# Group statistics from piece statistics sent through memory, in place of two matrix products a step

**Trace summary.** The page is one execution under the profiler, slowest core; times in us unless marked ns, Lnnn a source line. Parts: engine busy times, 40 slices in busy tenths (PEclk is TensorE's granted clock), DMA queues, the critical chain, the costliest instruction groups (busy, mean ns, idle before and its releaser), DMA issues.

```text
span 1663.4 us, 31382 instructions
## 1 busy us (share of the span) xinstructions
PE 1619.2 (97%) x13233; PEld 1132.4 (68%) x13233; DVE 1506.4 (91%) x2000; ACT 961.5 (58%) x1151; POOL 178.7 (11%) x181
## 2 busy tenths in 40 slices
PE   5999999999989999999999999999999999999997
PEld 4999999999985555555555555555555555555554
DVE  7888788999999999999999999999999999999984
ACT  4677677777776555555455455455455455555542
POOL 1333333335330000000000000000000000000000
PEclk9999999999998999999999999999999999999999
DMA  9799999999874554554554454455454455454443
GB/s 267 239 309 322 281 262 283 302 296 287 235 241 158 190 212 167 186 186 157 177 212 180 176 195 157 171 204 193 166 204 158 159 202 207 157 203 169 157 156 116
DMA packets 128000, 345.06 MB, mean 207 GB/s; under 512 B 20058, under 2 KB 86514, under 8 KB 127858
## 3 DMA queue, kind: packets, MB, share of 16 engines
q1 hardware_dynamic: 127858, 343.04, 61.5%
HBM read 239.97 MB, written 103.04 MB: 206 GB/s over the span
## 4 chain that ended last, share of the span: by engine, by line
PE 93%; DVE 3%; DMA 2%; ACT 1%; issue 1%; POOLq 0%; SPq 0%; POOL 0%; DVEq 0%
PE banks L1277 69%; PE banks L572 14%; PE banks L550 10%; DVE high L837 1%; DMA high<-band_vectors 1%; DMA low<-in_x_chunks 1%; DVE bn L792 0%; DVE low L986 0%; PE banks L527 0%; PE banks L532 0%; ACT high L662 0%; POOLq L118 0%; DMA high<-in_L_conv_dwk 0%; DVE mid L1399 0%; DVE high L1405 0%
## 5 line engine op out<-in xcount | busy, mean ns | idle before, releaser
L1277 PE MATMUL banks<-high,low 128*128 128x392 f16 x6912 | 1148.7, 328 | 2.1 <-ACT high L671 2.1
L1277 PEld LDWEIGHTS banks<-high,low 128*128 128x128 f16 x6912 | 669.4, 97 | 481.1 <-issue 4.4
L1332 ACT ACTIVATE high<-high,bias,scale 128x784 f32<-128x784 f32 (+2 forms) x130 | 137.2, 1106 | 393.8 <-DVE high L1469 393.8
L572 PE MATMUL banks<-high 120*128 120x168 f16 (+3 forms) x4608 | 308.6, 220 | 10.6 <-ACT high L671 5.1
L572 PEld LDWEIGHTS banks<-high 120*128 120x128 f16 (+1 forms) x4608 | 302.7, 98 | 14.2 <-ACT high L671 5.5
L837 DVE TENSOR_TENSOR high<-banks,high 120x1024 f16<-120x1024 f32 x192 | 234.2, 1220 | 31.5 <-ACT high L662 30.9
L662 ACT CAST high<-banks 120x1024 f16<-120x1024 f32 x192 | 194.1, 1011 | 106.8 <-PE banks L550 106.6
L1292 ACT CAST high<-high 128x1680 f16<-128x1680 f32 (+1 forms) x128 | 159.0, 1242 | 107.1 <-DVE high L1405 87.3
L550 PE MATMUL banks<-turn,mid 128*120 128x128 f32 (+1 forms) x1536 | 212.4, 283 | 6.3 <-DVE high L837 3.0
L1423 DVE TENSOR_TENSOR high<-high 128x1680 f16<-128x1680 f32 (+1 forms) x128 | 187.2, 1463 | 0.0
L550 PEld LDWEIGHTS banks<-turn,mid 128*120 128x120 f32 (+1 forms) x1536 | 167.6, 138 | 9.1 <-DVE high L837 4.6
(11 more groups left out here) (114 smaller groups left out, 820.1 us busy)
## 6 DMA issues: line engine op xcount, KB each, us to landing
low<-in_x_chunks SPq DMA_DIRECT2D x64, 784.0 KB, 15.3
depthwise_out<-high SPq DMA_DIRECT2D x32, 1568.0 KB, 13.8
high<-depthwise_out SPq DMA_DIRECT2D x64, 784.0 KB, 7.4
high<-in_x SPq DMA_DIRECT2D x64, 784.0 KB, 8.6
out<-high SPq DMA_DIRECT2D x63, 784.0 KB, 4.3
high<-band_vectors SPq DMA_DIRECT2D x64, 450.0 KB, 8.1
low<-in_x SPq DMA_DIRECT2D x16, 1624.0 KB, 7.8
mid<-in_x SPq DMA_DIRECT2D x16, 1624.0 KB, 7.8
```

The lines of the kernel that those rows point to most:

```text
L572: last = nc.tensor.matmul(dst, D[s][0:size, zd, c, v, :], band[:, r0:r0 + y1 - y0, 0:SW], start=(v == 0 and j == 0), stop=(v == BLOCKS - 1 ...
L1277: last = nc.tensor.matmul(acc, wt[k][:, zw, ci, dx, c * P:(c + 1) * P], U[h][:, zx, ci, PLACE[k], :, 2 * dx:2 * dx + W], start=(n == 0), s ...
L1332: done = nc.scalar.activation(dst, src, ACT.Silu, bias=bias1[:, c:c + 1], scale=scale1[:, c:c + 1])
```

**Timings so far.**

| | us |
|---|---|
| three runs | 1662.03, 1663.63, 1666.23 |
| median | 1663.63 |
| profiled execution, its own time | 1665.15 |
| profiled execution, its span | 1663.4 |
| PE busy over the span | 1619.2 (97%) |
| DVE busy over the span | 1506.4 (91%) |
| ACT busy over the span | 961.5 (58%) |
| Pool busy over the span | 178.7 (11%) |
| one `bn_aggr` over 42 values (L799, DVE) | 0.334 |
| one square root (L677, ACT) | 0.203 |
| one `bn_stats` (L792, DVE) | 0.613 |
| the four small operations of the scale (L823 to L829, DVE), busy time | 0.14, 0.22, 0.15, 0.16 |

**Task.**

```python
def _gn(v, G=32, eps=1e-5):
    B_, C_, H_, W_ = v.shape
    g = v.reshape(B_, G, C_ // G, H_, W_)
    m = jnp.mean(g, axis=(2, 3, 4), keepdims=True)
    s = jnp.var(g, axis=(2, 3, 4), keepdims=True)
    return ((g - m) / jnp.sqrt(s + eps)).reshape(v.shape)

rep = _silu(_bn(_conv(x, w3, 1), g1, b1, m1, v1) + _bn(_conv(x, w1, 0), g2, b2, m2, v2))
y = rep + _conv(x, dw7, 3, groups=DIM) + _conv(x, dwk, K // 2, groups=DIM)
...
x = x + _L0_conv_ref(_gn(x), ...)
```

**Change tried.** For chunks 3 to 31 Pool stores the piece statistics of each partition (7 x 6 float32, 168 bytes) to memory and loads them back so that every partition holds those of all 8 channels of its group (336 float32, 1344 bytes). One `bn_aggr` over the 336 values then gives the mean and variance of the group. This is done a step later than before: the statistics of chunk n + 2 in parts 1 and 2 of step n, where those of chunk n + 3 were done in parts 4 to 7. Chunks 0 to 2 keep the products. In Pool's order the exchange for chunk n + 3 stands behind the normalising of chunk n + 2.

```diff
+        def share_stats(n):
+            pool.wait_ge(q_pieces, (n + 1) * PIECES)
+            pool.dma_start(bn_d[n], bn[n % 2][:].rearrange("p k v -> p (k v)")).then_inc(pieces_stored, 16)
+            pool.wait_ge(pieces_stored, 16 * (n - ON_ARRAY + 1))
+
+            pool.wait_ge(q_aggr, n)
+            src = bass.AP(bn_d.tensor, bn_d[n].offset, [[GROUP_STATS, B], [0, CC], [1, GROUP_STATS]])
+            pool.dma_start(group, src).then_inc(group_loaded, 16)
+
         def step(n, m, s, r, q):
             if has(n, CHUNKS - 3):
                 normalise(n + 2, s, (q + 2) % X_SLOTS)
+            if has(n, CHUNKS - 4):
+                share_stats(n + 3)
...
-                if has(n, CHUNKS - 4):
-                    if c == CC - 2:
-                        group_mean(n + 3)
-                    if c == CC - 1:
-                        group_var(n + 3)
...
+                if ON_ARRAY - 2 <= n <= CHUNKS - 3 and c == 2:
+                    group_std(n + 2)
                 take_conv(n, m, s, c)
...
-                if has(n, CHUNKS - 4) and c == CC - 1:
-                    group_std(n + 3)
...
+        def group_stats(n, s):
+            dve.wait_ge(group_loaded, 16 * (n - ON_ARRAY + 1))
+            nc.vector.bn_aggr(mv[:], group).then_inc(q_aggr, 1)
+            dve.wait_ge(q_aggr, n + 1)
+            wait(dve, st_stored[s], n // 2 * 16)
+            wait(dve, xp_ready, (n - 1) * STRIPS)
+            nc.vector.tensor_scalar(neg[s][:], mv[:, 0:1], -1.0, None, ALU.mult)
+            nc.vector.tensor_scalar(var[:], mv[:, 1:2], GN_EPS, 1.0 / (XS * XS), ALU.add, ALU.mult).then_inc(q_var, 1)
...
             for c in range(CC):
-                if has(n, CHUNKS - 4) and c == 5:
-                    stat_deviation(n + 3, m + 1 + s, 1 - s)
...
-                if has(n, CHUNKS - 4) and c == PIECES - EARLY:
-                    stat_pieces_done(n + 3)
                 if has(n, CHUNKS - 2) and c < BLOCKS:
                     take_low(n + 1, 1 - s, c)
                 if has(n, CHUNKS - 4):
                     if c < PIECES - EARLY:
                         stat_piece(r + (q + 3) // 4, (q + 3) % 4, EARLY + c)
-                    if c == PIECES - EARLY:
-                        stat_aggregate(1 - s)
-                    if c == CC - 1:
-                        stat_variance(n + 3)
+                if ON_ARRAY - 2 <= n <= CHUNKS - 3:
+                    if c == 1:
+                        group_stats(n + 2, s)
+                    if c == 2:
+                        stat_scale(n + 2, s)
...
-                if has(n, CHUNKS - 4) and c == CC - 1:
-                    stat_scale(n + 3, 1 - s)
```

More of the change, by code:

```diff
@@ L51 @@
 X_SLOTS = 4
+PIECES = 7
+GROUP_STATS = CC * PIECES * 6
+ON_ARRAY = 3
 ACC = 3
-PIECES = 7
 EARLY = 3
@@ L115, in build @@
     dw_d = nc.dram_tensor("depthwise_out", [C, CELLS, B, CELL], F32, kind="Internal").ap()
+    bn_d = nc.dram_tensor("piece_stats", [CHUNKS, P, PIECES * 6], F32, kind="Internal").ap()
     st_d = nc.dram_tensor("gn_stats", [B, C, 2], F32, kind="Internal").ap()
@@ L130, in build @@
         mem.stp = [sb(root, f"stp{h}", [P, CT, 2]) for h in range(2)]
-        mem.turn = sb(root, "turn", [P, N3])
+        mem.turn = sb(root, "turn", [P, 2 * P + GROUP_STATS])
         mem.low = sb(root, "low", [P, LOW_SIZE])
@@ L152, in build @@
         first = depthwise(nc, root, sb, sem, bank, pair, mem, weights, consts, dw7, dwk, xc, x3, vec_d, sc_d, dw_d,
-                          st_d)
+                          bn_d, st_d)
         second = dense(nc, root, sb, sem, bank, banks, mem, x3, dw_d, st_d, out3)
@@ L235, in wait, with depthwise @@
         eng.wait_ge(sem, value)
-def depthwise(nc, ctx, sb, sem, bank, pair, mem, weights, consts, dw7, dwk, xc, x3, vec_d, sc_d, dw_d, st_d):
+def depthwise(nc, ctx, sb, sem, bank, pair, mem, weights, consts, dw7, dwk, xc, x3, vec_d, sc_d, dw_d, bn_d,
+              st_d):
     T, A, GS = pair, [bank[0], bank[1], bank[6]], bank[7]
@@ L245, in depthwise @@
     stage = Stage()
-    gmat, perm = mem.turn[:, 0:P], mem.turn[:, P:2 * P]
+    gmat, perm, group = mem.turn[:, 0:P], mem.turn[:, P:2 * P], mem.turn[:, 2 * P:2 * P + GROUP_STATS]
     Xa = [view(mem.low, q * HW, [HW])[0] for q in range(X_SLOTS)]
@@ L318, in depthwise @@
     st_stored = [sem(f"st_stored{s}") for s in range(2)]
+    pieces_stored, group_loaded = sem("pieces_stored"), sem("group_stats_loaded")
     q_pieces, q_aggr, q_gmean = sem("bn_pieces"), sem("bn_aggr"), sem("group_mean")
@@ L587, in weight_sum @@
             pe.wait_ge(w_mag, j + 1)
-            pe.wait_ge(q_var, n + 3)
+            if j == 0:
+                pe.wait_ge(w_step, 1)
+            else:
+                pe.wait_ge(w_abs, j)
             for co in range(CT):
@@ L598, in weight_rows @@
             pe.wait_ge(w_diag, 2 * CT)
-            pe.wait_ge(q_var, n + 3)
+            if i == 0:
+                pe.wait_ge(w_abs, W_PARTS)
+            else:
+                pe.wait_ge(w_row, i)
             for co in range(CT):
@@ L628, in step @@
                 if is_step(n, 3) and c == 1:
-                    pe.wait_ge(q_var, 6)
+                    pe.wait_ge(q_var, ON_ARRAY)
                     pe.wait_ge(bn_loaded, 16 * 12)
@@ L788, in stat_piece @@
                 dve.wait_ge(xa_loaded[q][0], r * 16 + 16)
+                wait(dve, pieces_stored, 16 * (r * X_SLOTS + q - 2 - ON_ARRAY + 1))
             if k * size < NT < (k + 1) * size:
@@ L1138, in dense @@
         place(Uf, [KW, RUN])
-    small.append(mem.turn[:])
+    small.append(mem.turn[:, 0:N3])
     assert at <= HIGH_SIZE
```

**Predicted.** PE bounds the kernel before at 14.2 us a step; the change's 16.5 us chain then makes PE wait. 29 rounds of 2.3 us are 67 us, on 1663.6 about 1731 us, between 1660 and 1790.

**After the run.** The edit cost 10.9% of the run time.

The changed kernel takes 1844.49 us, the median of four runs (1840.9 to 1849.33), against 1664.93 us before in the same series: a ratio of 1.109, 95% interval [1.107, 1.112], or 180 us more. The profiled execution has a span of 1839.9 us against 1663.4.

The account below looks back on a forecast made before the run.

Parts of the forecast that it names:

- a chain that closes on itself once a step: Depthwise stage: statistics release normalising, Pool exchanges the next pieces behind it, DVE waits; longer than PE's work, 67 us lost.
- the size of the round: Chain from one aggregate to the next: 9.0 us of DVE and Pool work plus store and load, 16.5 us.
- aggregate's start to the end of the scale, on DVE: DVE's links: `bn_aggr` 0.9 us, two small operations 0.3, `take_low` 1.22, `bn_stats` 0.61, four scale operations 0.8.
- hand-over and Pool's normalising: Pool's link of the round, normalising a chunk before the next exchange: 5.1 us.
- store, to the load's issue: Pool's store of the piece statistics, beside SP's nearly always busy queue: estimated 3.2 us a round.
- load, to the next aggregate: Pool's load of 172 KB that DVE's next aggregate waits for: estimated 4.3 us a round.
- the fastest 1 KB store of the kernel before: Starting point for both transfers: it landed in 2.7 us; two such give a 14.4 us round, already over the step.
- the forecast's step of 14.2 us: PE's time from one group product to the next step's, 14.18 us; the round's excess was 2.3 us, 29 times.
- The aggregate: DVE's `bn_aggr` over 336 values, estimated at 0.9 us from 0.334 us for 42, a link of the round.
- the 58 products that PE no longer makes: PE saves about 0.14 us a product, two a step in 29 steps: 8 us, not seen behind the chain.
- three small operations: Small DVE operations that the change was said to remove; no time was given for them.
- The case for a faster kernel: Transfers land in under 2.5 us each, the chain hides behind PE: 1656 us; faster by over 0.3% had chance 0.15.

**Why the prediction was wrong.**

**The direction and the mechanism held.** The forecast was slower, 1731 us in a range of 1660 to 1790; measured are 1844 us. It named a chain that closes on itself once a step: aggregate, scale, normalising by Pool, store, load, aggregate. This is the main cause of the measured outcome. The round takes 20.3 us where a step took 14.5 on average; 28 such rounds lose 162 us, and the step that waits for the first exchange 11 us more, together 173 of the 175.7 us that the stage lost. With DVE no longer waiting for the load, but both transfers still running, the kernel took 1710 us, 134 us less; with the store alone off the chain 1768 us, 76 us less, as its shorter round says (17.7 us). From the 1710 us, an aggregate over 42 values in place of 336 took off another 32.5 us and leaving out the exchange 8.6 more; 6 us above the kernel before were left.

**The step that failed is the size of the round**, 16.5 us in the forecast, and in it above all the load, put at 4.3 us and measured at 6.85. Term by term:

| | forecast, us | measured, us |
|---|---|---|
| aggregate's start to the end of the scale, on DVE | 3.83 | 4.28 |
| hand-over and Pool's normalising | 5.1 | 5.22 |
| store, to the load's issue | 3.2 | 3.97 |
| load, to the next aggregate | 4.3 | 6.85 |
| round (the forecast's parts were rounded to 9.0) | 16.5 | 20.33 |

The load was 2.55 us short, two thirds of the miss. The forecast started from the fastest 1 KB store of the kernel before, 2.7 us, and added a little for the busy queue and for 172 KB. The bytes were the wrong reason: a load of 21 KB in its place landed after 6.2 us in the median, only 0.8 us of the mean went, and the kernel stayed at 1841 us. What counts is the moment. SP issues its bands, store and input, about 4 MB a step, in a bunch. In the changed kernel the loads, all issued beside them, landed after 4.4 to 8.3 us. The stores landed after 1.8 us when they went out 0.85 us or more ahead of the bunch (11 of 12), and after 5.6 to 8.0 us when two or three of SP's transfers were in flight (all 8). With the store taken off the chain, four loads of the full 172 KB went out while none of SP's was in flight, and landed after 2.7 to 3.5 us.

The Trainium skill, "DMA: Bandwidth & Descriptors", section "Anatomy of one DMA — SWDGE (gpsimd) path", fits a transfer issued by GpSimd as 2.0 us plus its bytes at 436 GB/s: as estimates, 2.05 us for the store and 2.4 us for the load. The transfers of a quiet moment agree roughly, the stores with 1.8 us and the four loads with 2.7 to 3.5; the changed kernel's loads with their median of 6.8 and fastest of 4.4 us do not, and here the measurement decides. The Trainium skill, same page, section "Issuing engines are not separate DMA queues", says that transfers of all engines run on the same 16 DMA engines and interleave there; the 5.6 to 8.0 us of the stores beside SP's transfers agree with that.

**Why 3.8 us weighed so much.** Only what a round has over the step costs time. By the forecast's step of 14.2 us, an error of a quarter in the round made the excess 6.15 instead of 2.3 us, 2.7 times as much. That step was a single undisturbed one; the average of 14.5 makes the excess 5.8 us, and would have made the forecast some 10 us lower, not better. The range went only to 18.5 us a round, while the kernel before already showed a median of 14.4 us for a 1 KB store. That one is issued by SP, among SP's own transfers, and how much of its time is its place in that queue no run separates; but it was a sign of how busy the transfers were, and the range should have held it.

**The aggregate had a second price that the forecast left out.** It was put at 0.9 us and only into the round; it takes 1.67 us, 0.77 more, of which the other terms on DVE, put a little too high, took back 0.32. With the chain open it costs the array time by itself: 336 values against 42 are 1710 against 1677.5 us, 32.5 us. It stands between two copies that free the PSUM pairs, and PE's wait for those copies between 150 and 350 us went from 0.4 to 13.8 us with it. So opening the chain alone would not have made the change pay.

**The gain was small, as forecast.** 8 us were put on the 58 products that PE no longer makes, two a step. With the chain open and the small aggregate, the 23 steps from the end of step 1 to the end of step 24 took 329.1 us, and 335.0 before, 0.26 us a step; as the 335.0 hold one step of 17.7 us, this only fits the estimate and does not prove it. But even with no exchange at all the later place of the statistics gave it back: 1669 against 1663 us. From the end of step 28 to the dense stage alone it took 8.0 us more than before (55.2 and 47.2). How much of this belongs to Pool's late strips stays open. DVE was said to lose three small operations; it loses two (58 instructions fewer over the kernel), which changes no term.

**The case for a faster kernel** asked for transfers that land in under 2.5 us each. Half of the stores did; no load did.

**What to carry to other kernels.**

Before a small computation is moved off a busy engine by way of memory, write down the round from its result back to its own next start, with every landing time in it, and compare that with the step: latency counts there, far more than bytes or idle engines. Take the landing time from transfers issued beside the same traffic, not from the fastest of the trace, and widen the range by the excess over the step rather than by the round.

**What the runs showed of the hardware.**

`bn_aggr` over 42 values takes 0.334 us, over 336 values 1.672 us: 4.55 ns a value beyond the first 42, while `bn_stats` over 448 values takes 0.614 us.

A transfer of 172 KB issued by Pool landed after 2.7 us with none of SP's in flight, and after 6.8 us in the median beside them; one of 21 KB after 1.8 and up to 8.0 us.

Waits cost PE its clock as well. The windows of the kernel after, the granted clock being the number behind the counts (then the DMA share and GB/s):

```profile
340.00:347.00 7.00, 7.00 (x93) 6.97 (x91) 5.27 (x10) 5.13 (x9) 0.25 (x1) 1.00 0.88 219
347.00:355.00 8.00, 1.27 (x21) 1.14 (x18) 1.11 (x1) 0.00 (x0) 0.54 (x1) 0.77 0.95 344
356.90:361.00 4.10, 4.01 (x28) 3.93 (x29) 4.00 (x10) 2.51 (x4) 2.74 (x4) 0.50 0.02 0
366.00:374.00 8.00, 7.71 (x104) 7.55 (x102) 4.24 (x6) 4.02 (x5) 0.54 (x1) 1.00 0.88 279
```

PE was busy all through the first; after 8.7 us of idle time it ran at 0.50, which is 1.2 GHz, and later again at 1.00, 2.4 GHz. At 0.50 eight transposes took 1.96 us, at 1.00 they took 1.07. DMA is as uneven: 344 GB/s in the second window, none in the third.
